# Audio tower on one core: filter, h products and statistics of the next batch moved into the turn of its predecessor

**Trace summary.** The page is one execution under the profiler, slowest core; times in us unless marked ns, Lnnn a source line. Parts: engine busy times, 40 slices in busy tenths (PEclk is TensorE's granted clock), DMA queues, the critical chain, the costliest instruction groups (busy, mean ns, idle before and its releaser), DMA issues. The chain is left out here.

```text
span 1216.1 us, 23977 instructions
## 1 busy us (share of the span) xinstructions
PE 1052.4 (87%) x8061; PEld 808.9 (67%) x8125; DVE 630.9 (52%) x1655; ACT 360.6 (30%) x733; POOL 328.9 (27%) x287
## 2 busy tenths in 40 slices
PE   4688999999899899899899989985089999999990
PEld 3366776776677677678677667754067777887870
DVE  3743545365265355454536436533656666676650
ACT  4122223223232222222222323222133443443430
POOL 3400100400310310230040031031434555555541
PEclk9689989999899998998999999896589999999995
DMA  2220130140141132123114013119435566666547
GB/s 89 47 47 12 54 64 15 56 114 16 54 104 27 50 81 50 33 82 62 20 61 105 16 54 83 24 47 375 129 66 92 91 95 95 95 96 95 90 71 220
DMA packets 107058, 93.57 MB, mean 77 GB/s; under 512 B 63160, under 2 KB 100160, under 8 KB 106072
## 3 DMA queue, kind: packets, MB, share of 16 engines
q1 hardware_dynamic: 83600, 53.00, 18.1%
q0 software_dynamic: 22016, 37.85, 15.8%
q10 hardware_dynamic: 1360, 1.58, 0.4%
HBM read 37.28 MB, written 42.15 MB: 65 GB/s over the span
## 5 line engine op out<-in xcount | busy, mean ns | idle before, releaser
L533 POOL DMA_INDIRECT x_slots<-xn,slot_now x96 | 96.2, 1002 | 405.0 <-DVE slot_now L764 374.1
L1285 POOL DMA_INDIRECT sums<-y,rows x104 | 161.8, 1556 | 146.0 <-DVE y L1346 111.9
L587 ACT ACTIVATE probs<-act_bank 128x512 f32<-128x512 f32 x192 | 114.7, 597 | 270.6 <-PE act_bank L1053 270.6
L809 DVE TENSOR_REDUCE neg_max<-dve_bank 128x4 f32<-128x512 f32 x192 | 126.4, 689 | 131.9 <-PE dve_bank L1028 131.0
L1028 PE MATMUL dve_bank<-k_high,q_blocks 128*128 128x128 f32 x768 | 137.5, 315 | 0.0
L1051 PE MATMUL act_bank<-q_blocks,k_high 128*128 128x512 f32 x192 | 124.7, 649 | 0.0
L1028 PEld LDWEIGHTS dve_bank<-k_high,q_blocks 128*128 128x128 f32 x768 | 120.3, 199 | 5.6
L1409 PE MATMUL y_bank<-x_h_xn,prod_t 128*128 x416 | 107.9, 383 | 0.0
L1047 PE MATMUL act_bank<-qmask_and_max,query_mask 66*128 66x512 bf16 x192 | 81.9, 427 | 26.5 <-DMA qmask_and_max<-max_t 26.4
L1402 PE MATMUL in_bank<-w_in_high,rows_high 128*128 x208 | 92.6, 445 | 3.7 <-issue 3.4
L820 DVE COPY out_t<-out_bank 128x256 f32<-128x256 f32 x96 | 40.6, 423 | 103.9 <-PE out_bank L1068 103.9
(11 more groups left out here) (189 smaller groups left out, 1739.4 us busy)
## 6 DMA issues: line engine op xcount, KB each, us to landing
rows<-x_slots SPq DMA_DIRECT2D x104, 129.0 KB, 2.5
q_blocks<-q_split SPq DMA_DIRECT2D x256, 48.0 KB, 2.4
sums<-h_kept SPq DMA_DIRECT2D x8, 768.0 KB, 3.7
out<-sums SPq DMA_DIRECT2D x8, 736.0 KB
x_h_xn<-in_x POOLq DMA_DIRECT2D x8, 640.0 KB, 5.0
w_in_staged<-in_w_in_t SPq DMA_DIRECT2D x1, 4096.0 KB, 21.5
v_b<-v_a SPq DMA_DIRECT2D x8, 408.0 KB, 3.9
v_b<-v_a SPq DMA_DIRECT2D x8, 340.0 KB, 5.2
```

Of the source, the lines that this page charges most:

```text
L533: pool.indirect_dma_start(out=x_slots, out_offset=bass.IndirectOffsetOnAxis(ap=slot_now[:, k, i:i + 1], axis=0), in_=xn2[:, i, :], in_offs ...
L587: act.activation(probs[:, m % 3, :, :], bank.rearrange("p (h q) -> p h q", h=HC), ACT.Exp).then_inc(act_copied, 1)
L809: dve.tensor_reduce(neg_max[:, g, j * PAIRS:(j + 1) * PAIRS], bank.rearrange("p (a k) -> p a k", a=PAIRS), AX.X, ALU.max, negate=True).the ...
L1285: pool.indirect_dma_start(out=sums, out_offset=bass.IndirectOffsetOnAxis(ap=rows[:, k, D + 1:D + 2].bitcast(mybir.dt.uint32), axis=0), in_ ...
```

**Old kernel.**

| what | before |
| --- | --- |
| time, median of 3 runs | 1211.2 us (1210.56 to 1214.18) |
| profiled execution, its time / span | 1217.81 us / 1216.1 us |
| busy: TensorE, VectorE, ScalarE, GpSimd | 1052.4, 630.9, 360.6, 328.9 us |
| TensorE waits for maxima placed by DMA (L1047), to 900 us | 26.4 us in 9 |
| TensorE waits for normalised h rows (L979), to 900 us | 17.8 us in 3, all in the first turn |
| TensorE waits for output copies (L1079), to 900 us | 9.2 us in 16 |
| TensorE waits for transposed rows (L943, L1013), to 900 us | 6.1 us in 8 and 2.7 us in 7 |
| TensorE waits for max_parts (L1038), to 900 us | 4.7 us in 9 |

**Task.**

```python
# x (8, 750, 256); the kernel handles 751 rows of each batch, padded to 768
def token_mixer(x, Wv, bv, Wo, bo, decay_w):        # 32-tap causal filter, then two products
    s = conv(pad(x), decay_w)
    return (s @ Wv.T + bv * sum(decay_w)) @ Wo.T + bo
def attention(x, W_qkv, W_out):                     # 16 heads of 16, window of 64, softmax
    q, k, v = split(x @ W_qkv)
    return softmax(q @ k.T * 0.25 + window_mask) @ v @ W_out
def experts(x, router_w, w_in, b_in, w_out, b_out): # top 2 of 8
    gate = top2(softmax(x @ router_w.T))
    g, u = split(x @ w_in + b_in)
    return sum(gate * ((silu(g) * u) @ w_out + b_out))
h = token_mixer(x)
h = h + attention(layernorm(h))
h = h + experts(layernorm(h))
```

**Patch.** The head of batch t+1 (filter, h products, additions, statistics) is taken from the start of turn t+1 and put into turn t, between the value products and the first block scores; only the head of batch 0 stands before the first turn. The rows of h are normalised in turn t at score steps 14 to 19, one a step. Statistics are taken after each pair of rows rather than after all six. The router products, which stood around the second transposed maxima, now stand ahead of the filter, and the transposes for them stand ahead of the last two value products. GpSimd copies h to `h_kept` before it builds the masks in the first turn, and does the pow for the next batch after that. The counts of the two rings come from tables of all fills. The waits for the scattered rows stand just before the rows are written again.

```diff
+NORM_AT = 14
 ...
 # TensorE
             def turn(t):
-                if has_head:
-                    filtered()
-
-                    row_products("h", st, "filtered", mix_w, conv_done)
                 if has_tail:
 
-                    pe.wait_ge(dve_copied, dve_has_out_of_last(t))
+                    pe.wait_ge(dve_copied, dve_has(t - 1, "out", NT - 1))
                     transposed("attn_t", attn_rows)
-                    row_products("proj", attn_t, "attn_t", wout_sb)
+                    row_products(t, "proj", attn_t, "attn_t", wout_sb)
                 if has_head:
                     transposed("xn_t", xn, lambda n: pe.wait_ge(xn_ready[0], t * NT + n))
                     pe.wait_ge(act_copied, act_has(t, "xn_t", 2))
                     project_queries()
                     project_keys()
-                    for i in range(NT):
+                    for i in range(4):
                         project_values(i)
                 if has_tail:
                     transposed("xn2_t", xn2_cols, lambda n: pe.wait_ge(xn_ready[1], (t - 1) * NT + n))
+                if has_head:
+                    for i in range(4, NT):
+                        project_values(i)
 ...
+                if has_tail:
+                    pe.wait_ge(act_copied, act_has(t, "xn2_t", 2))
+                    for i in range(NT):
+                        route(i)
+                if has_next:
+                    filtered(t + 1)
+                    row_products(t + 1, "h", st, "filtered", mix_w, conv_done)
                 pe.wait_ge(dve_copied, dve_has(t, "key", 2))
                 for f in range(EARLY_FILLS):
                     block_scores(f)
                     if f == STEPS + 2:
                         maxima_back(0)
-                if has_tail:
-                    pe.wait_ge(act_copied, act_has(t, "xn2_t", 2))
-                    for i in range(NT // 2):
-                        route(i)
                 maxima_back(1)
-                if has_tail:
-                    for i in range(NT // 2, NT):
-                        route(i)
 # VectorE
+            def first_moments(b):
+                for k in range(3):
+                    dve.wait_ge(dve_filled, dve_full(b, "h", k))
+                    bank = dve_slot(b, "h", k)
+                    dve.tensor_tensor(h[:, 2 * k:2 * k + 2, :], bank.rearrange("p (i d) -> p i d", i=2),
+                                      bias_h[:, :].unsqueeze(1).to_broadcast([P, 2, D]), ALU.add).then_inc(dve_copied, 1)
+                    dve.wait_ge(dve_copied, dve_has(b, "h", k))
+                    for i in (2 * k, 2 * k + 1):
+                        last = dve.bn_stats(stats[:, 0, i, :], h[:, i, :])
+                head_step(last)
+                dve.sem_inc(dve_passed, 1)
+                for i in range(NT):
+                    last = dve.bn_aggr(moments[:, 0, i, :], stats[:, 0, i, :])
+                head_step(last)
+                dve.tensor_scalar(var_eps[:, 0, :], moments[:, 0, :, 1], EPS, None, ALU.add).then_inc(var_ready[0], 1)
 ...
-                if has_head:
-                    for k in range(3):
-                        bank = fill("h", k)
-                        dve.tensor_tensor(h[:, 2 * k:2 * k + 2, :], bank.rearrange("p (i d) -> p i d", i=2),
-                                          bias_h[:, :].unsqueeze(1).to_broadcast([P, 2, D]), ALU.add).then_inc(dve_copied, 1)
-                    dve.wait_ge(dve_copied, dve_has(t, "h", 2))
-                    norm_moments(h, 0, head_step)
-                    norm_rows(h, xn, 0, t)
 ...
                 if has_tail:
-                    norm_rows(h2, xn2_cols, 1, t - 1)
+                    for k in range(K):
+                        dve.wait_ge(scattered[k], (t - 1) * N_SCATTER)
+                    dve.wait_ge(rstd_ready[1], t)
+                    for i in range(NT):
+                        norm_row(h2, xn2_cols, 1, i)
 ...
+                if has_tail:
+                    shift_logits()
+                if has_next:
+                    dve.wait_ge(h_copied, t + 1)
+                    first_moments(t + 1)
                 for f in range(EARLY_FILLS):
                     row_maxima(f)
-                if has_tail:
-                    shift_logits()
 ...
+                    if has_next and NORM_AT <= m < NORM_AT + NT:
+                        if m == NORM_AT:
+                            dve.wait_ge(rstd_ready[0], t + 2)
+                        norm_row(h, xn, 0, m - NORM_AT)
 # GpSimd
+            def first_rstd(b):
+                pool.wait_ge(var_ready[0], b + 1)
+                pool.tensor_tensor(rstd[:, 0, :], var_eps[:, 0, :], half_neg[:, :], ALU.pow).then_inc(rstd_ready[0], 1)
+                if b + 1 < B:
+
+                    pool.wait_ge(conv_done, b + 1)
+                    load_x(b + 1)
+
+            def turn(t):
 ...
                     pool.tensor_copy(h_kept[:, :, :], h[:, :, :]).then_inc(h_copied, 1)
+                    if not has_tail:
+                        masks_late()
+                if has_next:
+                    first_rstd(t + 1)
 # ScalarE
+                if has_next:
+                    filtered_rows(t + 1)
+                if has_tail:
+                    exponentials()
                 maxima(0)
                 maxima(1)
-                if has_tail:
-                    exponentials()
```

More of the change, by code:

```diff
@@ L86, in block_of @@
     return m // STEPS // DC * STEPS + m % STEPS
[L89 to L105, removed]
@@ L108, in copied_count, with act_fills @@
[L108 to L117, removed]
+def act_fills():
+    fills = [(0, "filtered", k) for k in range(3)]
+    for t in range(B + 1):
+        names = []
+        if t > 0:
+            names += [("attn_t", k) for k in range(3)]
+        if t < B:
+            names += [("xn_t", k) for k in range(3)] + [("value", k) for k in range(2)]
+        if t > 0:
+            names += [("xn2_t", k) for k in range(3)]
+        if t < B:
+            names += [("value", 2)]
+        fills += [(t, *n) for n in names]
+        if t + 1 < B:
+            fills += [(t + 1, "filtered", k) for k in range(3)]
+        if t < B:
+            fills += [(t, "maxima", g) for g in range(2)]
+            for m in range(SCORES):
+                fills.append((t, "scores", m))
+                if m in MAXIMA_AT:
+                    fills.append((t, "maxima", MAXIMA_AT[m]))
+    return {f: n for n, f in enumerate(fills)}
@@ new lines, in dve_fills @@
+def dve_fills():
+    fills = [(0, "h", k) for k in range(3)]
+    for t in range(B + 1):
+        names = []
+        if t > 0:
+            names += [("proj", k) for k in range(3)]
+        if t < B:
+            names += [("query", g) for g in range(CHUNKS)] + [("key", k) for k in range(3)]
+        fills += [(t, *n) for n in names]
+        if t + 1 < B:
+            fills += [(t + 1, "h", k) for k in range(3)]
+        if t < B:
+            names = [("max", f) for f in range(EARLY_FILLS)]
+            for m in range(SCORES + 2):
+                if m in FILL_AT:
+                    names.append(("max", FILL_AT[m]))
+                if m in OUT_AT:
+                    names.append(("out", OUT_AT[m]))
+                if t > 0 and m == RANK_AT:
+                    names.append(("rank", 0))
+            names.append(("out", NT - 1))
+            fills += [(t, *n) for n in names]
+        else:
+            fills.append((t, "rank", 0))
+    return {f: n for n, f in enumerate(fills)}
@@ L120, in token_mixer_and_attention @@
+ACT_FILLS, DVE_FILLS = act_fills(), dve_fills()
 def token_mixer_and_attention(nc, x, wv, bv, wo_t, bo, decay_rev, w_qkv, w_out, router_t,
@@ L299, in act_free, with act_full, dve_full @@
         def act_free(turn, name, k):
-            return free_count(ACT_ORDER, ACT_HEAD, turn, name, k)
+            return ACT_FILLS[turn, name, k] + 1
         def act_has(turn, name, k):
-            return copied_count(ACT_ORDER, ACT_HEAD, turn, name, k)
+            return ACT_FILLS[turn, name, k] + 1 + RING
+        def act_full(turn, name, k):
+            return ACT_FILLS[turn, name, k] + 1
         def dve_free(turn, name, k):
-            return free_count(DVE_ORDER, DVE_HEAD, turn, name, k)
+            return DVE_FILLS[turn, name, k] + 1
         def dve_has(turn, name, k):
-            return copied_count(DVE_ORDER, DVE_HEAD, turn, name, k)
+            return DVE_FILLS[turn, name, k] + 1 + RING
+        def dve_full(turn, name, k):
+            return DVE_FILLS[turn, name, k] + 1
         def act_slot(turn, name, k):
-            return act_bank[:, position(ACT_ORDER, ACT_HEAD, turn, name, k) % RING, :]
+            return act_bank[:, ACT_FILLS[turn, name, k] % RING, :]
         def dve_slot(turn, name, k):
-            return dve_bank[:, position(DVE_ORDER, DVE_HEAD, turn, name, k) % RING, :]
+            return dve_bank[:, DVE_FILLS[turn, name, k] % RING, :]
         def parts_of(turn):
```

(127 more changed lines are left out.)

88 lines of the change are left out of this document (18 added, 70 removed).

**Forecast.** TensorE was taken to bound the eight attention turns with unchanged work, so its waits and the granted clock decide. Sum: 1211 + 15 + 15 - 1, with some chance of relief in the first turn: 1236 us, range 1214 to 1250.

**After the run.** Change in run time: +2.5%.

The changed kernel took 1242.28 us (median of 4 runs, 1235.41 to 1250.48) where the kernel before took 1212.07 us: a ratio of 1.0251, 95% interval 1.0182 to 1.032. It is slower by 30 us. Four further runs on another occasion gave 1247.4 us (1245.93 to 1249.02), ratio 1.0291 [1.0274, 1.0308].

A forecast was written before the change was run, and what follows sets the result against it.

The forecast's parts named there:

- The boundary between turns: Attention transposes ahead of the filter: 0.81 us wait, 1.7 us more lost, 0.4 us wait gone; 2.1 us at seven boundaries, 15 us.
- The maxima: First block scores to first scores: 14.4 us where 12.1 us stood; 2.3 us in six turns, 15 us with the eighth.
- The eighth turn: From first block scores to first scores in the eighth turn: about 1 us lost, against 2.3 us in six turns.
- The first turn: Statistics between the additions save 1.4 us once; masks behind the copy of h may free the first batch's rows.
- The strongest way to the other side: First turn: masks behind the copy of h free the first batch's rows; up to 17.8 us of TensorE's waits come back.
- the other side: First-turn waits up to 17.8 us come back and boundaries keep full clock: near 1205 us; chance of faster 0.13.
- a relief in the first turn: Some chance of time gained in the first turn, allowed for in the sum of 1236 us.

**Why the prediction was right, and where its steps were off.**

**The measured outcome and its main cause.** The kernel became 30 us slower (ratio 1.0251). The cause is that the h products with VectorE's work on them (additions, statistics, normalisations) and the router products were moved: with only these put back, and the filter left in its new place, it took 1212.2 us, ratio 0.9994 [0.9983, 1.0006]. The moved work had been cover, that is, it filled time in which TensorE would otherwise have waited for VectorE. At the start of a turn, filter and h products ran while VectorE finished the last attention rows, and the h products alone are enough for that (with the filter moved and they put back, a wait of 0.8 us is left at the last boundary alone); the router products ran while VectorE finished the second maxima. In their new place the h products bring VectorE statistics exactly where TensorE waits for VectorE's row maxima. TensorE does the same work, and in an ordinary turn of 98.8 us that became 102.3 us its idle time grew from 5.8 to 8.7 us: new waits of 0.81 us before the attention transposes, 1.17 us before the fourth block score, and 1.68 instead of 0.39 us before the second transposed maxima. The normalisations, put among the scores, show no cost: from the first scores to the wait before the attention transposes the changed kernel took 49.6 us where 51.6 us stood.

**The boundary between turns: the mechanism held, and so did its size.** The prediction read from the last boundary of the old profile, which has no filter behind it, that the attention transposes would wait 0.81 us and run at half clock, and put 2.1 us on each of seven boundaries. Measured in the changed kernel: 0.81 us of wait, and 8.3 us for the attention transposes and the projection where 7.1 us stood, 2.0 us together. Putting the attention transposes first in the old kernel cost 25 us, but that edit also uncovered the normalised rows (0.56 us and 0.18 us of waits), so it does not size the boundary.

**The maxima: the waits held, the clock was left out.** The prediction put VectorE's addition, statistics, aggregation and variance at 2.3 us of lag, said that the router products would no longer cover anything, and came to 14.4 us from the block scores to the first scores, the router products included, where 12.1 us stood. Measured: 2.6 us of router products and 11.3 us from the first block score to the first scores, 13.9 us, so 1.8 us more than before and not 2.3. The wait that the router products had hidden stood in the old profile too, in the first turn, which has none:

```profile
73.71 0.22 PE L1038 MATMUL act_bank<-ident_b,max_parts 128*48 128x128 bf16 x1 [1.68 <-DVE max_parts L713]
```

What the prediction had no term for is the clock behind the router products: the filter there took 5.26 instead of 3.52 us, 1.7 us more. In exchange the first scores ran at full clock, and the scoring stage without the wait at its end took 2.0 us less. These two missed terms nearly cancel, and the half-clock time of an ordinary turn stayed at 10.2 us. So the turn grew by 2.0 + 1.8 + 1.7 - 2.0 = 3.5 us.

**The eighth turn was mis-sized.** The prediction gave it about 1 us of loss before its scores and 2.1 us at the boundary; the turn lost 7.9 us, 6.7 of them between its last value product and its first scores. It has no filter and no h products of a next batch, so the block scores follow the router products directly, and the granted clock was 0.51 from 783 to 804 us, 20.5 us of half clock in two profiles. With the router products back in their old place and the rest of the change kept, the half clock there was 6.8 us and the turn 92.4 us.

**The first turn gained nothing to speak of.** The prediction saved 1.4 us there through the earlier statistics, and left a chance that moving the masks behind the copy of h would free the rows. The variance did follow the last addition 1.3 us sooner, but the six normalisations, spread between GpSimd's long instructions, took 17.85 instead of 14.91 us:

```profile
29.22 17.85 DVE L722 TENSOR_SCALAR x_h_xn<-x_h_xn,moments,rstd 128x256 f32<-128x256 f32 x6 [1.49 <-POOL rstd L510]
...
30.70 7.06 POOL L527 COPY h_kept<-x_h_xn 128x1536 f32<-128x1536 f32 x1
...
37.73 5.34 POOL L474 MEMSET qmask_and_max<- 64x6144 bf16 x1
```

The copy, 1.46 us in later turns, took 7.06 us beside them. So the rows came 1.6 us later behind the last addition than before, not sooner. The 1.4 us by which all that lies ahead of the second turn's attention transposes grew is no measure of the change: 1.8 us more had already passed when the last addition ended (26.09 instead of 24.29 us), and in the second profile of the changed kernel the same stretch was 0.6 us shorter than in the kernel before (136.28 and 136.93 us). From the last addition on, it was 0.4 us shorter in both. The strongest way to the other side, 17.8 us of waits coming back, didn't happen: the waits for these rows were 18.9 us.

The Trainium skill, GPSIMD Engine Reference, section Architecture, says that GpSimd's physical SBUF ports are shared with VectorE. The rows agree: both engines' instructions stretch where they meet, and in later turns of the kernel before, where they do not meet, neither does (2.28 us for the six rows, 1.46 us for the copy).

**The sum came out near, in part by luck.** Predicted 1236 us, measured 1242.3 and, in four further runs, 1247.4. The prediction's terms add up to 1240 us; the 4 us below that stand for a relief in the first turn that did not come. (Its 1205 us for the other side is not reached by its terms either: without the clock at the boundaries and with the 17.8 us back they give about 1210.) At 2.1 + 2.3 us a turn it gave six ordinary turns 26 us, and they lost 22.6; it gave the eighth turn 3 us, and that lost 7.9. The two misses offset each other.

Nor can the losses be taken out one by one. Putting the statistics behind the maxima removed a wait of 1.2 us a turn and gave 1244.7 us, at most 3 us gained; putting the router products back gave 1239.7 us, and the gain was in the eighth turn; both together gave 1226.3 us. In each kernel with one of these edits the ordinary turn stayed at 102.4 to 102.5 us: its idle time was 1.3 us shorter, and it held 13.6 us of half clock instead of 10.2. The 14 us left by both edits went when h products and statistics returned to the boundary. No run isolates the boundary, but the profile with both edits puts nearly all of it there: seven waits of 0.81 us, and attention transposes and projection of 8.2 to 8.4 us in five turns where 7.2 us stood, 11 us together, while its block scores had no such wait.

The Trainium skill, TensorE: Matmul & The Clock Gate, section Part 1: The HAM clock gate, says that the gate follows how busy TensorE has been recently and knows a half and a full state. The rows agree on the two states, 0.50 and 1.00, and most low stretches in the attention turns stand behind short waits (0.81 and 3.0 us) or behind the small router products. The eighth turn agrees less: there the half clock held for 20.5 us while TensorE was busy 19.5 of 21.0 us, and why it held is open.

**What to carry to other kernels.**

Before work is moved away from a point, ask what it covers there: here the filter and h products hid VectorE's last attention rows, and the router products its second maxima. Both hidden waits could be read beforehand, where the cover was missing: 0.81 us at the one boundary that had no filter, and 1.68 us in the one turn that had no router products. Statistics should not be placed ahead of a reduction that can only just keep pace with TensorE. And the gain of removing one short wait can't be read alone: in two kernels here it came back in full as half clock in the same ordinary turn, so remove the waits together and compare the whole turn.

**What the runs showed of the hardware.**

- A turn's length can hold still while its waits change: the changed kernel, the two made from it with only the router products or only the statistics put back, and the kernel before with only the attention transposes moved first all took 102.3 to 102.5 us a turn on the mean, with idle times of TensorE from 6.9 to 8.8 us and half-clock times of 10.2 or 13.6 us. The kernel before and the one with only the filter moved took 98.6 and 98.9 us; only the one with router products and statistics both put back lay between, at 99.4 to 100.7 us.
- Half clock with TensorE nearly without idle time: from 783 to 804 us it was busy 19.5 of 21.0 us at a granted clock of 0.51. Block scores followed each other every 1.2 us there instead of 0.63, and the idle time was the 1.5 us before the second transposed maxima.
- A GpSimd copy of 128x1536 f32 took 7.06 us beside VectorE's normalisations, 1.46 us alone. Three of the six normalisations there ended 0.15 us behind a GpSimd instruction (at 37.92, 43.22 and 47.07 us behind ends at 37.77, 43.07 and 46.92).
